# The FFN's k product as three f32r products instead of one fp32 product

**Profiler page.** The page is one execution under the profiler, slowest core; times in us unless marked ns, Lnnn a source line. Parts: engine busy times, 40 slices in busy tenths (PEclk is TensorE's granted clock), DMA queues, the critical chain, the costliest instruction groups (busy, mean ns, idle before and its releaser), DMA issues.

```text
span 1224.3 us, 21934 instructions
## 1 busy us (share of the span) xinstructions
PE 1164.5 (95%) x6356; PEld 623.8 (51%) x6356; DVE 984.9 (80%) x1265; ACT 745.5 (61%) x924; POOL 321.1 (26%) x363
## 2 busy tenths in 40 slices
PE   6999879999999999999999996999999999999997
PEld 5777623333333333389767774333333333334985
DVE  4885458899999999977878762889899999998774
ACT  3334158878787877851343431787877877877232
POOL 3132322133243233201011420222343243241110
PEclk9999989999999999999999998899999999999999
DMA  6034742444354351121220349143544544410211
GB/s 253 27 150 169 132 107 31 93 67 89 88 79 84 82 90 67 36 71 36 69 72 1 138 146 161 44 55 92 99 54 93 97 62 90 92 57 15 70 48 57
DMA packets 43590, 102.98 MB, mean 84 GB/s; under 512 B 10304, under 2 KB 18624, under 8 KB 36800
## 3 DMA queue, kind: packets, MB, share of 16 engines
q1 hardware_dynamic: 43520, 102.14, 36.3%
HBM read 59.92 MB, written 25.43 MB: 70 GB/s over the span
## 4 chain that ended last, share of the span: by engine, by line
PE 64%; DVE 15%; issue 12%; POOL 3%; DMA 3%; ACT 2%; DVEq 1%; POOLq 0%; ACTq 0%; SPq 0%
PE pc L578 25%; DVE acc L1173 9%; PE pd L504 6%; PE pa L565 4%; PE pd L492 3%; PE pc L478 3%; PE pb L469 3%; PE pc L701 2%; PE pb L565 2%; PE pd L565 2%; ACT probs L836 2%; PE pb L523 2%; POOL probs L924 2%; PE pc L523 2%; PE pb L701 2%
## 5 line engine op out<-in xcount | busy, mean ns | idle before, releaser
L1173 DVE TENSOR_TENSOR acc<-acc,probs 128x1024 f32<-128x1024 f32 (+3 forms) x528 | 554.2, 1050 | 74.9 <-POOL probs L924 25.0
L578 PE MATMUL pc<-probs,vb 128*64 128x512 f32 (+3 forms) x2560 | 526.8, 543 | 4.0 <-DMA vb<-slots 1.5
L924 POOL TENSOR_SCALAR_AFFINE_SELECT probs<-probs 128x256 f32<-128x256 f32 x256 | 235.1, 924 | 532.2 <-ACT probs L836 529.6
L578 PEld LDWEIGHTS pc<-probs,vb 128*64 128x64 f32 x2560 | 161.9, 138 | 275.2 <-issue 217.6
L836 ACT ACTIVATE probs<-pa 128x1024 f32<-128x1024 f32 (+3 forms) x208 | 186.3, 895 | 154.1 <-PE pa L565 142.7
L836 ACT ACTIVATE probs<-pb 128x1024 f32<-128x1024 f32 (+2 forms) x224 | 208.3, 930 | 27.5 <-DVE acc L1173 25.2
L836 ACT ACTIVATE probs<-pd 128x1024 f32<-128x1024 f32 (+3 forms) x208 | 181.1, 871 | 9.6 <-PE pc L578 4.5
L565 PEld LDWEIGHTS pa<-qs,ks 49*128 49x128 f32 x416 | 39.2, 185 | 152.1 <-ACT probs L836 104.2
L565 PE MATMUL pa<-qs,ks 49*128 49x512 f32 (+3 forms) x416 | 97.2, 464 | 11.3 <-DMA qs<-shift_scratch 10.1
L565 PE MATMUL pb<-qs,ks 49*128 49x512 f32 (+2 forms) x448 | 88.2, 387 | 12.1 <-ACT probs L836 11.9
L565 PE MATMUL pd<-qs,ks 49*128 49x512 f32 (+3 forms) x416 | 77.1, 365 | 4.1 <-ACT probs L836 4.1
(11 more groups left out here) (139 smaller groups left out, 1514.4 us busy)
## 6 DMA issues: line engine op xcount, KB each, us to landing
vb<-slots SPq DMA_DIRECT2D x16, 1024.0 KB, 9.1
rden<-rden_scratch SPq DMA_DIRECT2D x32, 512.0 KB, 6.5
qs<-qk_scratch SPq DMA_DIRECT2D x96, 128.0 KB
ks<-qk_scratch SPq DMA_DIRECT2D x96, 128.0 KB
qk_scratch<-q_parts SPq DMA_DIRECT2D x8, 1024.0 KB, 4.2
qk_scratch<-k_parts SPq DMA_DIRECT2D x8, 1024.0 KB, 4.2
x_sb<-in_x SPq DMA_DIRECT2D x8, 512.0 KB, 3.6
out<-x_sb SPq DMA_DIRECT2D x8, 512.0 KB, 3.0
```

The costliest lines, as they stand in the source:

```text
L578: last = mm(pc[h * LAT:(h + 1) * LAT, c % 2, off:], vb[par][:, j, h * LAT:(h + 1) * LAT], probs[u % NP_BUF][:, h, off:], start=u in FIRST, ...
L924: g.affine_select(out=tile, in_=tile, compare_op=ALU.is_ge, fill=0.0, base=0, pattern=[[0, 2], [1, P]], channel_multiplier=-1).then_inc(ma ...
L1173: v.tensor_tensor(a, a, probs[u % NP_BUF][:, :, off:], ALU.add).then_inc(summed, 1)
```

**Starting point.**

- median of 3 runs: 1226.31 us
- the profiled execution's own time, and its span: 1226.01 us, 1224.3 us
- granted clock of TensorE, mean: 0.982
- busy: TensorE, VectorE, ScalarE, GpSimd: 1164.5, 984.9, 745.5, 321.1 us
- chain that ended last: PE, DVE, issue: 64%, 15%, 12%
- k product (line 469), 128 records: 60.2 us busy
- FFN stages, start of the first k product: about 19.5, 575.0, 621.6 and 1174.4 us

**Task.**

```python
def ffn(x, W_r, W_k, W_v, mu_r, mu_k):
    x_prev = concatenate([zeros, x[:, :-1, :]], axis=1)
    xr = mu_r * x + (1.0 - mu_r) * x_prev
    xk = mu_k * x + (1.0 - mu_k) * x_prev
    r = sigmoid(einsum('btc,dc->btd', xr, W_r))
    k = einsum('btc,dc->btd', xk, W_k)          # the product that is changed
    return r * einsum('btc,dc->btd', square(relu(k)), W_v)

x = x + 0.5 * ffn(layernorm(x))
x = x + attn(layernorm(x))       # 16 heads, causal, latent 64
x = x + 0.5 * ffn(layernorm(x))
```

**Change tried.** Each k product is computed from parts: W_k = w_k_high + w_k_low and x_k = xk_high + xk_low, where the high part is the value rounded to f32r and the low part the rest, also stored as f32r. The products high x high, high x low and low x high are added up in the same PSUM bank. GpSimd and ScalarE make the parts of W_k once, at the start. For each chunk ScalarE rounds x_k between its square and its sigmoid, and VectorE subtracts after the statistics of the normalisation (w = 0, and the first chunk of w = 1), or right after the mix. The mix now makes x_k before x_r, each with a signal of its own.

```diff
+        w_k, w_k_low = place("w_k", [P, KT, C], fp32, wk_bytes), place("w_k_low", [P, KT, C], f32r, wk_bytes)
+        w_k_high = sb("w_k_high", [P, KT, C], f32r)
...
@@ TensorE, ffn
-                    pe.wait_ge(mixed, ff(b, w, c) + 1 + 1)
+                    pe.wait_ge(xk_low_made, ff(b, w, c) + 1)
                     pe.wait_ge(k_relu, ff(b, w, c) + 1)
...
+                    steps = [(kt, ws, xs) for kt in range(KT)
+                             for ws, xs in ((w_k_high, xk_high), (w_k_high, xk_low), (w_k_low, xk_high))]
                     for mt in range(KT):
-                        for kt in range(KT):
-                            last = mm(pb[:, mt, :], w_k[:, kt, mt * P:(mt + 1) * P], x_k[c % 2][:, kt, :],
-                                      start=kt == 0, stop=kt == KT - 1)
+                        for k, (kt, ws, xs) in enumerate(steps):
+                            last = mm(pb[:, mt, :], ws[:, kt, mt * P:(mt + 1) * P], xs[c % 2][:, kt, :],
+                                      start=k == 0, stop=k == len(steps) - 1)
                     last.then_inc(k_made, 1)
 
+                    pe.wait_ge(mixed, ff(b, w, c) + 1 + 1)
                     pe.wait_ge(gate_ready, ff(b, w, c) + 1)
...
@@ ScalarE
+                    if c + 1 < NCH:
+                        round_xk(b, w, c + 1)
                     act.wait_ge(gate_made, ff(b, w, c) + 1)
...
                         with act.If(b < BATCH - 1):
+                            round_xk(b + 1, 0, 0)
                             copy_xnt(b + 1, 0, 1)
+
+            def round_xk(b, w, c):
+                act.wait_ge(k_mixed, ff(b, w, c) + 1)
+                A(xk_high[c % 2][:], x_k[c % 2], ACT.Copy).then_inc(xk_high_made, 1)
...
@@ VectorE
-                for dst, mu in ((x_r, mur), (x_k, muk)):
+                for dst, mu, made in ((x_k, muk, k_mixed), (x_r, mur, mixed)):
...
+            def lower_xk(b, w, c):
+                dve.wait_ge(xk_high_made, ff(b, w, c) + 1)
+                v.tensor_tensor(xk_low[c % 2][:], x_k[c % 2], xk_high[c % 2][:].bitcast(fp32),
+                                ALU.subtract).then_inc(xk_low_made, 1)
...
@@ VectorE, ffn
                     if c + 3 < NCH:
-                        normalise(b, 2 * w, c + 3)
+                        ln_stats(b, 2 * w, c + 3)
+                        lower_xk(b, w, c + 1)
+                        ln_apply(b, 2 * w, c + 3)
                     elif w == 0:
-                        normalise(b, 1, c + 3 - NCH)
-                    elif c >= 2:
-                        with dve.If(b < BATCH - 1):
-                            normalise(b + 1, 0, c - 2, ahead=True)
-                            if c == NCH - 1:
-                                mix(b + 1, 0, 0, ahead=True)
+                        ln_stats(b, 1, c + 3 - NCH)
+                        if c + 1 < NCH:
+                            lower_xk(b, w, c + 1)
+                        ln_apply(b, 1, c + 3 - NCH)
+                    else:
+                        if c + 1 < NCH:
+                            lower_xk(b, w, c + 1)
+                        if c >= 2:
+                            with dve.If(b < BATCH - 1):
+                                normalise(b + 1, 0, c - 2, ahead=True)
+                                if c == NCH - 1:
+                                    mix(b + 1, 0, 0, ahead=True)
+                                    lower_xk(b + 1, 0, 0)
```

More of the change, by code:

```diff
@@ L88, in sem @@
             return ctx.enter_context(nc.semaphore(name))
-        w_r, w_k, w_v = sb("w_r", [P, KT, C]), sb("w_k", [P, KT, C]), sb("w_v", [P, KT, C])
+        w_r, w_v = sb("w_r", [P, KT, C]), sb("w_v", [P, KT, C])
+        wk_bytes = region("wk_bytes", 4 * KT * C)
+        w_k, w_k_low = place("w_k", [P, KT, C], fp32, wk_bytes), place("w_k_low", [P, KT, C], f32r, wk_bytes)
+        w_k_high = sb("w_k_high", [P, KT, C], f32r)
         mur, muk = sb("mur", [P, KT]), sb("muk", [P, KT])
@@ L173, in macaron_block @@
         prod = place("prod", [P, BPC, C], fp32, ks_at[1] + TILE)[:]
+        xk_parts = [[place(f"xk_{part}{i}", [P, KT, CH], f32r, slots_bytes + (3 + j) * SLOT + i * TILE) for i in range(2)]
+                    for j, part in enumerate(("high", "low"))]
+        xk_high, xk_low = xk_parts
         kact = [probs[i] for i in range(2)]
@@ L218, in macaron_block @@
         mixed = sem("mixed")
+        k_mixed = sem("k_mixed")
+        xk_high_made, xk_low_made, wk_high_made, wk_low_made = (
+            sem("xk_high_made"), sem("xk_low_made"), sem("wk_high_made"), sem("wk_low_made"))
         gate_made, gate_ready = sem("gate_made"), sem("gate_ready")
@@ L611, in _ @@
             pe.wait_ge(kc_copied, 3)
+            pe.wait_ge(wk_low_made, 1)
             with pe.Fori(0, BATCH) as b:
@@ L765, in _ @@
             copy_xnt(0, 0, 0)
+            act.wait_ge(w_loaded, 16 * 5)
+            A(w_k_high[:], w_k[:], ACT.Copy).then_inc(wk_high_made, 1)
             act.wait_ge(kc_done, 1)
@@ L769, in _ @@
             act.wait_ge(kc_copied, 2)
+            round_xk(0, 0, 0)
             copy_xnt(0, 0, 1)
@@ L849, in _ @@
                 high_parts(b, Y_SPLITS[EARLY:])
-                for c in range(2):
-                    copy_xnt(b, 2, c)
+                copy_xnt(b, 2, 0)
+                round_xk(b, 1, 0)
+                copy_xnt(b, 2, 1)
                 ffn(b, 1)
@@ L887, in _ @@
                 ln_power(0, 0, c)
+            pool.wait_ge(wk_high_made, 1)
+            g.tensor_tensor(w_k_low[:], w_k[:], w_k_high[:].bitcast(fp32), ALU.subtract).then_inc(wk_low_made, 1)
             pool.wait_ge(w_high, 2)
@@ L990, in mix @@
                                                       cur[:, kt, 0:CH], ALU.mult, ALU.add)
-                last.then_inc(mixed, 1)
+                    last.then_inc(made, 1)
+            def lower_xk(b, w, c):
+                dve.wait_ge(xk_high_made, ff(b, w, c) + 1)
+                v.tensor_tensor(xk_low[c % 2][:], x_k[c % 2], xk_high[c % 2][:].bitcast(fp32),
+                                ALU.subtract).then_inc(xk_low_made, 1)
             def add_ffn(b, w, c):
@@ L1052, in _ @@
             v.tensor_tensor(w_kc_low[:], pc[:, :, 0:C], w_kc[:].bitcast(fp32), ALU.subtract).then_inc(kc_copied, 1)
+            lower_xk(0, 0, 0)
             lead = count[0]
@@ L1218, in _ @@
                         mix(b, 1, 0)
+                        lower_xk(b, 1, 0)
                 ffn(b, 1)
```

**Outcome.** Run time went up by 1.2%.

The changed kernel takes 1239.81 us, the median of four runs (1237.04 to 1243.11), beside 1226.44 us for the kernel before: a ratio of 1.0115 (95% interval 1.0102 to 1.0128). It is about 13.4 us slower. The profiled execution took 1240.15 us and has a span of 1238.3 us, 14.0 us more than before's.

A forecast was written before the change was run, and what follows sets the result against it. It took TensorE to look like the FFN limit but VectorE to be full too and set the pace; +2.5, +3 and -0.3, written as 5.3, on 1226.3 gave 1231.5 us, between 1226.5 and 1236.0 in eight cases of ten.

The forecast's parts named there:

- +2.5 us for the first FFN: First FFN stage: second k product waits until 38.0 instead of 35.3, 2.7 later; its 0.65 saving returns only in the last turn.
- +3 for the second FFN and the first of batch 1: Handover to batch 1, where TensorE already waits 1.17 us for xn: subtraction adds 1.2 at the first and second k products.
- -0.3 for the last: Last FFN stage: it has slack at its end, so about 0.3 us is gained.
- nothing for the attention: Attention of both batches: the forecast's sum has no term for it.
- the price of the product: TensorE, each FFN k product: twelve f32r products of 512 columns take 2.78 us instead of 3.43.
- 16 x 0.65 = 10.4: Sixteen FFN turns: what the shorter k product would give back in us if TensorE alone were the limit.
- VectorE is full in an FFN turn: FFN turn of 11.2 us: VectorE's only real gap is 1.58 us, and x_k is done just as TensorE wants it.
- the late start of the product: FFN k product: it waits for the subtraction, so in the middle turn it can start at 649.6 instead of 648.3.
- the gap of 1.58 us ahead of xn: VectorE's wait for GpSimd's rstd in the FFN turn: the 1.22 us subtraction fits there, turn stays at some 11.3 us.
- one offset of 2.7 us at the second k product: First FFN stage: the product waits until 36.8 + 1.2 = 38.0 instead of 35.3; the stage pays this once.

**Why the prediction was right in direction and wrong in size.**

The prediction was 1231.5 us, in a range of 1226.5 to 1236.0; the kernel took 1239.8. That it would be slower, and that VectorE would be why in the FFN, held. It was a sum of +2.5 us for the first FFN with what follows up to the attention, +3 for the second FFN and the first of batch 1, and -0.3 for the last (5.2 us, written as 5.3), and nothing for the attention. The profiled executions differ by 14.0 us, 8.8 more than that sum: 3.7 of the 8.8 lie in the FFN stretches and 5.1 in the attention.

**The main cause.** VectorE's new subtraction of x_k costs more than TensorE's shorter product gives, by the time it takes and by what its instructions do to the attention. With the subtraction left out and everything else of the change kept, the kernel took 1222.1 us, 17.7 less than with it (10.7 less in the FFN stretches and 8.6 less in the attention, in the profiled executions); with the fp32 product put back and the subtraction kept, it took 1243.2.

**Right: the price of the product.** Twelve f32r products were put at 2.78 us from the projections, and take 2.8 at full clock, against 3.43 for the fp32 ones. With VectorE's subtraction still there this shorter product is worth 2.4 us over the FFN stretches (353.1 us with the fp32 product, 350.7 with the f32r ones), not 16 x 0.65 = 10.4.

**Right: VectorE is full in an FFN turn.** It turned in 11.3 us before. Letting TensorE start the product on the high parts early removed its wait at the head of the product, but the first FFN stretch ended at 136.4 us beside 136.5: VectorE's turn set it. In all that kernel took 1235.4 us, so the late start of the product is 4.4 us of the loss at most.

**Wrong: the step that the subtraction fits into the gap of 1.58 us ahead of xn, so that VectorE's turn stays at 11.3 us.** The gap was not free time. In it GpSimd worked out what VectorE waited for, and GpSimd could not do so beside the subtraction: its 128x4 addition took 1.00 us in place of 0.23, xn came 0.8 later, and the turn became 12.1 us. With the subtraction left out the addition fell back to 0.23 and the gap to 1.58; with the subtraction moved ahead of the statistics the addition was 0.23 too, but the turn 12.5, the whole subtraction longer, and the kernel took 1240.5 us. It happens 8 times, 6.2 us of GpSimd's time in all. In the first stage VectorE's xn is 0.8, 1.6, 2.4 and 3.1 us later, turn by turn. The forecast put +2.5 on the first stretch and +3.2 was measured, but it had that as one offset of 2.7 us at the second k product less one saving. Measured, the k products slip by 3.5, 4.5 and 5.3 us and 2.1 come back: that the two sums lie so near is in part luck.

**Missing: TensorE's clock.** The prediction had TensorE wait longer and priced only the wait. At the handover to batch 1 TensorE waited 2.99 us in place of 1.17, ran its transposes and k product at about half clock, and took 6.46 us for them in place of 4.37. These 2.1 us lie on the chain of waits. The second stretch was put at +3 and came to +6.3: 1.9 us are the later xn at the handover, 2.1 the clock, and 2.3 the three turns of batch 1, 0.8 us longer each. In the first stage the second k product ran at a granted 0.61 after 2.51 us of idle time and took 4.4 us in place of 2.8; there VectorE set the pace, and it cost nothing that can be read. The last stretch was put at -0.3 and came to -0.6.

**Wrong: the attention at nothing.** It was left out of the sum without a reason, and grew by 5.1 us, the largest single part of the miss. VectorE stalls there for about 10 us; with four instructions more ahead of it, the stall falls ahead of the first accumulation instead of behind the second, and in batch 0 it ends 32.0 us behind the last value products in both kernels, so the first two accumulations, which came ahead of it before, now come late. The kernel before the change with four tiny memsets at the head of VectorE's program took 1231.2 us beside 1226.0, with its attention 5.8 us longer and its FFN unchanged; with the same four at the end of the program, 1226.1. That four VectorE instructions more ahead of the attention move the stall, and cost 5 us, is shown. What the stall is, is not, but in all sixteen stalls of the eight traces a DMA packet that the profile calls "instruction" ends 1.5 to 1.8 us ahead of its end, so it looks like a wait for VectorE's own instructions.

**What to carry to other kernels.**

An idle gap of a full engine is only free if the one it waits for can work beside what is put there: look at who ends the gap, and whether the two engines get in each other's way. Before work is moved off the engine that looks like the limit (here TensorE, 95% busy), take the turn time of the next one from the trace; of 16 x 0.65 = 10.4 us that TensorE was spared, 2.4 reached the FFN stretches, since VectorE turned in 11.3 us too. A wait that grows can also cost clock behind it: 2.99 us of idle time were followed by 6.46 us of work that had taken 4.37. And compare the stages that a change doesn't touch: a few instructions more can shift a stall far behind them.

**What the runs showed of the hardware.**

- A VectorE subtraction of two SBUF tiles (128x1024, fp32, 1.19 us) holds up a GpSimd addition on 128x4 values until it ends: 1.00 us against 0.23. The same is seen at the start, the other way round too: GpSimd's subtraction for w_k_low (128x512) took 2.03 us beside VectorE, where one of that size, w_q_low, took 1.28, and the x_k mixing beside it 2.30 us in place of 1.41.
- VectorE's stall at the start of the attention lasts 8.0 to 10.0 us where it can be read alone, with the DMA engines about fully busy (share 0.92 to 1.10 in windows of 5 us there). With four VectorE instructions more ahead it takes the place ahead of the first accumulation. In all eight kernels it ends 30.3 to 32.0 us behind the mark at the last value products, and a packet of 8 KB of the queue "q14 instruction" ends 1.5 to 1.8 us ahead of its end. The Trainium skill, page "Runtime: NRT & Kernel Launch", section "Instruction fetch mechanics", says that each engine fetches its own instructions by DMA in blocks of 256, that crossing a block boundary is mostly hidden, and that a taken branch outside the window stalls.
- TensorE's granted clock fell behind waits. After 2.99 us of idle time the stretch of 5.6 us at 617.3 us was granted 0.50, and after 1.90 us, in the kernel without the subtraction, twelve products of 512 columns were granted 0.62 and took 4.45 us in place of 2.90; after 1.17 us, at the same place before the change, 4.37 us of work ran at 1.00.
- The attention, with the same instructions, took 879.0 to 882.5 us in both batches together with the stall behind the second accumulation, and 884.6 to 888.3 with the stall ahead of the first.
